# Preparation and node tables in one block, ranks inside tiles in the keys' iterations, and two turned tiles of h loaded ahead of the places between the nets

## The edit

The two first blocks become one, `prepare`. x is loaded by tiles, the weights net by net between them; the one-hots of all destinations and the counts come ahead of the first node tile, the one-hots by two comparisons in bf16 for each group. The look-up's table is split into two bf16 halves, with two matmuls for each tile in place of one in fp32; the scan, the start and the look-ups stand in tiles 0 to 9. `in_tile` and `finish` go: the comparison inside tiles is now `rank` in the keys' iterations (rows of destinations loaded there by SyncE), `places` adds it to the looked-up start, and `place_sums` makes the rows of the sums between the nets. The first edge rows are loaded by `prepare`. Between the nets two tiles of hT are loaded ahead of the places, and two parts of h instead of four stand ahead of the turned ends.

```diff
 class Ranks:
-    ONE_HOTS = [(0, 1, 2), (3, 4, 5), (6, 7, 8), (9,), (), (), (), (), (), ()]
-    LOOKUPS = [NONE] * 6 + [((0,), (1,), ()), ((2,), (3,), (4,)), ((5,), (6,), ()), ((7,), (8,), (9,))]
-    IN_TILE = [NONE] * 6 + [((0,), (1,), ()), ((2,), (3,), (4,)), ((5,), (6,), ()), ((7,), (8,), (9,))]
+    # in prepare: LOOKUPS = [(), (), (), (0,), (1,), (2,), (3, 4), (5,), (6, 7), (8, 9)]
...
     def one_hots(self, dve, g):
-        (two comparisons, a difference, a sum and a multiply-add in fp32)
+        for to, of, width in ((self.high, self.high_b, self.HIGH), (self.low, self.low_b, self.LOW)):
+            dve.tensor_tensor(to[:, tiles, :], of[:, tiles].unsqueeze(2).to_broadcast([P, self.BANK, width]),
+                              self.count[:, 0:width].unsqueeze(1).to_broadcast([P, self.BANK, width]), ALU.is_equal)
...
     def copy_counts(self, act, g):
-        act.activation(self.counts[:, :, self.group(g)].rearrange("h l t -> h t l"),
-                       self.pB[g % 2][0:self.HIGH, :].rearrange("h (t l) -> h t l", l=self.LOW), ACT.Copy)
+        act.activation(self.counts[:, :, self.group(g)],
+                       self.pC[g % 2][0:self.HIGH, :].rearrange("h (t l) -> h l t", l=self.LOW), ACT.Copy)
...
     def look_up(self, pe, g):
         for k in range(first, first + self.TURNS):
+            pe.wait_ge(self.turn_ready, k + 1)
             if k + 1 < self.GROUPS * self.TURNS:
                 self.turn(pe, k + 1)
-            pe.wait_ge(self.turn_ready, k + 1)
             for t in range(self.TURN):
-                pe.matmul(self.pL[...], self.turned[k % 2][:, t, :], base[:, :, k * self.TURN + t], start=True, stop=True)
+                pe.matmul(to, self.turned[k % 2][:, t, :], self.base_hi[:, :, k * self.TURN + t], start=True, stop=False)
+                mm = pe.matmul(to, self.turned[k % 2][:, t, :], self.base_lo[:, :, k * self.TURN + t], start=False, stop=True)
...
+def prepare(nc, w, keep, dram):
...
+        def _(act):                       # ScalarE
+            for g in range(EARLY):        # EARLY = 4
+                ranks.copy_counts(act, g)
+            act.wait_ge(small_in, 7 * 16)
+            centre("q")
+            roots(0)
+            for g in range(EARLY, Ranks.GROUPS):
+                ranks.copy_counts(act, g)
+            copy_hT(0)
+            centre("k")
+            roots(1)
+            centre("v")
+            for n in range(T):
+                squares(n)
+                (copy_turned for the look-ups of n)
+                if n + 1 < T:
+                    copy_hT(n + 1)
+                copy_qT(n)
...
+        def _(pe):                        # TensorE
+            for g in range(Ranks.GROUPS):
+                ranks.count_group(pe, g)
+            turn_h(0)
+            for n in range(T):
+                first_layer(n, "q")
+                if n:
+                    second_layer(n - 1)
+                first_layer(n, "k")
+                for g in LOOKUPS[n]:
+                    ranks.look_up(pe, g)
+                if n + 1 < T:
+                    turn_h(n + 1)
+                first_layer(n, "v")
+                turn_query(n)
+            second_layer(T - 1)
...
 def edges(nc, w, keep, late, dram):
...                                       # VectorE
+            def rank(i, s, net, t):
+                if t == 0:
+                    take_destinations(i, s, net)
+                dve.scalar_tensor_tensor(out=equal[s][:, t, :], in0=drow[s][:, t, :], scalar=dcol[s][:, t:t + 1], in1=earlier[:, :],
+                                         op0=ALU.is_equal, op1=ALU.mult, accum_out=rank_of[s][:, t:t + 1])
+            def places(i, s, net):
+                dve.tensor_copy(keep.in_rank[:, tiles], rank_of[s][:, :])
+                dve.tensor_tensor(keep.place_i[0:EDGE_ROWS, tiles], keep.found[0:EDGE_ROWS, tiles], rank_of[s][0:EDGE_ROWS, :], ALU.add)
...
                 if t == 1:
                     each_of("v", compare, at(1), 0)
+                    each_of("k", rank, at(1), 0)
                 if t == 2:
                     each_of("v", compare, at(1), 1)
+                    each_of("k", rank, at(1), 1)
                     each_of("v", compare, at(1), 2)
+                    each_of("k", rank, at(1), 2)
                 if t == 3:
                     each_of("v", compare, at(1), 3)
+                    each_of("k", rank, at(1), 3)
+                    each_of("k", places, at(1))
...                                       # SyncE, between the nets
+                for n in range(2):
+                    load_hT(n)
                 for t in range(SUPER):
                     sp.wait_ge(out_done[t], 16 * SUPERS)
                 sp.dma_start(place, dram.logits.rearrange("(p j) f -> p j f", p=P)).then_inc(place_in, 16)
-                for n in range(SUPER):
+                for n in range(2, SUPER):
                     load_hT(n)
...                                       # TensorE, between the nets
-                for n in range(4):
+                for n in range(2):
                     part_of_h(n)
                 (ends turned)
-                part_of_h(4)
+                part_of_h(2)
                 (carry turned)
-                for n in range(5, T):
+                for n in range(3, T):
                     part_of_h(n)
```

More of the change, by code:

```diff
@@ new lines, in look_up @@
+            mm.then_inc(self.looked, 1)
+def prepare(nc, w, keep, dram):
+    with ExitStack() as ctx:
+        m = Memory(nc, ctx, "prep")
+        R, T = NODE_ROWS, NODE_TILES
+        EARLY = 4
+        HALVES = (slice(0, EARLY), slice(EARLY, T))
+        LOOKUPS = [(), (), (), (0,), (1,), (2,), (3, 4), (5,), (6, 7), (8, 9)]
+        ZERO_AT = (5, 7)
+        nets = "qkv"
+        x = m.sb("x", [R, T, D])
+        b1 = {n: m.sb(f"b1_{n}", [P, D]) for n in nets}
+        b2q = m.sb("b2q", [P, D])
+        b2k = m.sb("b2k", [P, D])
+        be_q = m.sb("be_q", [P, KC])
+        g_q = m.sb("g_q", [P, KC])
+        w2q = m.sb("w2q", [P, KC, D])
+        w1_hi = {n: m.sb(f"w1_hi_{n}", [P, KC, D], F32R) for n in nets}
+        w1_lo = {n: m.sb(f"w1_lo_{n}", [P, KC, D], F32R) for n in nets}
+        less_mean = {n: m.sb(f"less_mean_{n}", [P, KC + 2]) for n in nets}
+        scratch = m.sb("scratch", [P, D], BF16)
+        flag = m.sb("flag", [P, EDGE_TILES])
+        fill = m.sb("fill", [P, EDGE_TILES])
+        stats = m.sb("stats", [R, T, 6])
+        mv = m.sb("mv", [R, T, 2])
+        var = m.sb("var", [R, T])
+        root = m.sb("root", [R, T])
+        rstd = m.sb("rstd", [R, T])
+        tmp = m.sb("tmp", [R, T])
@@ L573, in node_tables @@
         q_row = [m.sb(f"q_row{b}", [R, Q_W]) for b in range(2)]
-        q_bias = m.sb("q_bias", [R, D])
-        pT = m.ps("pT")
-        pF = {net: m.ps(f"pF_{net}") for net in "kvq"}
-        pQ = m.ps("pQ")
-        ranks = Ranks(m, keep, dram)
-        zero = m.sb("zero", [P, SUM_W // 2])
-        zero_ready = m.sem("zero_ready")
-        zeroed = m.sem("zeroed")
-        w2_loaded = m.sem("w2_loaded")
-        own = m.sem("dve_own")
+        q_bias = first
+        zero = m.sb("zero", [P, SUM_W // 2])
+        pH = m.ps("pH")
+        pN = m.ps("pN")
+        pF = {n: m.ps(f"pF_{n}") for n in nets}
+        pQ = m.ps("pQ")
+        pR = m.ps("pR")
+        pL = m.ps("pL")
+        ranks = Ranks(m, keep, [pR, pQ], pL)
+        room, room_b = ranks.room[0], ranks.room[1][:, :].bitcast(F32)
+        whole = {n: of.rearrange("p (r f) -> p r f", r=KC) for n, of in
+                 (("q", room[:, 0:KC * D]), ("k", room[:, KC * D:2 * KC * D]), ("v", room_b[:, 0:KC * D]))}
+        whole_e = {"v": room[:, 2 * KC * D:2 * KC * D + D], "k": room_b[:, KC * D:KC * D + D]}
+        rows_i = q_norm[0:HALF, 0:4 * EDGE_ROWS].bitcast(I32).rearrange("t (h i p) -> t h i p", h=2, i=2)
+        rows = ranks.picked[0:HALF, :, :].rearrange("t b l -> t (b l)").rearrange("t (h i p) -> t h i p", h=2, i=2)
+        pad_i = first[0:HALF, 0:2 * P].bitcast(I32).rearrange("t (h p) -> t h p", h=2)
+        x_in = [m.sem(f"x_in{n}") for n in range(T)]
+        w1_in = {n: m.sem(f"w1_in_{n}") for n in nets}
+        w2_in = m.sem("w2_in")
+        small_in = m.sem("small_in")
+        idx_in = m.sem("idx_in")
+        consts = m.sem("consts")
+        pool_own = m.sem("pool_own")
+        own = m.sem("own")
+        rows_ready = m.sem("rows_ready")
+        rows_turned = m.sem("rows_turned")
+        rows_taken = m.sem("rows_taken")
+        rows_stored = m.sem("rows_stored")
+        var_ready = m.sem("var_ready")
+        root_ready = m.sem("root_ready")
+        summed = m.sem("summed")
+        mean_ready = m.sem("mean_ready")
+        rounded = {n: m.sem(f"rounded_{n}") for n in nets}
+        split = {n: m.sem(f"split_{n}") for n in nets}
         h_ready = m.sem("h_ready")
@@ L607, in _, with load_x, load_w1 @@
         def _(sp):
-            sp.dma_start(w2q[:, :, :], w["hq_W2"].rearrange("(r p) n -> p r n", p=P)).then_inc(w2_loaded, 16)
+            def load_x(n):
```

(160 more changed lines are left out.)

660 lines of the change are left out of this document (268 added, 392 removed).

## The program it belongs to

```python
h = layernorm(x)
kv_in = concat([h[src], edge_feat])               # 512 + 128 features
k = mlp_k(kv_in); v = mlp_v(kv_in)                # mlp: relu(ln(x @ W1 + b1) * g + be) @ W2 + b2
q = mlp_q(h)
logits = sum(q[dst] * k, per head) / sqrt(32)     # 16 heads
mx = segment_max(logits, dst)                     # per destination node
ex = exp(logits - mx[dst])
alpha = ex / segment_sum(ex, dst)[dst]
out = segment_sum(alpha * v, dst)
x = x + (mlp_out(concat([out, h])) + h)           # then x + expert layer of layernorm(x)
```

## Baseline

| | us |
|---|---|
| median of 3 runs | 2148.91 (2143.18 to 2152.24) |
| profiled execution, its own time | 2157.74 |
| its span | 2156.0 |
| TensorE matmul busy | 1890.1 (88%) |
| VectorE busy | 1427.7 (66%) |
| ScalarE busy | 1158.7 (54%) |
| mean granted clock of TensorE | 0.934 |

### Profiler output for the unedited kernel

How to read it: one execution, slowest core, us unless ns; L and a number is a source line. 1 busy time by engine, 2 the same in 40 slices (tenths; PEclk the granted TensorE clock), 3 DMA queues, 4 the chain that set the end, 5 groups by cost and what they waited for, 6 DMA issues and landing times. The chain is left out here.

```text
span 2156.0 us, 35503 instructions
## 1 busy us (share of the span) xinstructions
PE 1890.1 (88%) x8866; PEld 1455.7 (68%) x8866; DVE 1427.7 (66%) x3316; ACT 1158.7 (54%) x2207; POOL 1209.5 (56%) x1098
## 2 busy tenths in 40 slices
PE   0678994999999999999799999999999999478592
PEld 0456663788888888888358888788887878335361
DVE  3767554677777777777567777777777777257422
ACT  2342222666666666668246677676666666234220
POOL 0000112677777777777228788788887786433121
PEclk9987785999999999999899999999999999789697
DMA  5422333755555655655447777777777778545133
GB/s 145 152 75 84 90 102 91 227 170 153 176 172 152 173 175 152 173 176 157 152 109 133 146 150 144 131 144 146 147 146 150 140 137 200 108 139 171 49 118 120
DMA packets 207414, 306.09 MB, mean 142 GB/s; under 512 B 60207, under 2 KB 117775, under 8 KB 206963
## 3 DMA queue, kind: packets, MB, share of 16 engines
q0 software_dynamic: 77840, 194.90, 38.8%
q1 hardware_dynamic: 126003, 105.52, 17.3%
q10 hardware_dynamic: 3504, 4.88, 0.7%
HBM read 217.83 MB, written 86.89 MB: 141 GB/s over the span
## 5 line engine op out<-in xcount | busy, mean ns | idle before, releaser
L1620 PE MATMUL edges_pL<-edges_w_hi,edges_hid_hi 128*128 128x512 f32 x1280 | 529.2, 413 | 7.0 <-DVE edges_hid_lo L1410 6.9
L1622 PE MATMUL edges_pL<-edges_w_hi,edges_hid_lo 128*128 128x512 f32 x1280 | 508.2, 397 | 0.0
L1621 PE MATMUL edges_pL<-edges_w_lo,edges_hid_hi 128*128 128x512 f32 x1280 | 507.1, 396 | 0.0
L1178 POOL DMA_INDIRECT sums<-edges_wide,edges_out_at x160 | 271.6, 1697 | 78.7 <-issue 36.5
L1620 PEld LDWEIGHTS edges_pL<-edges_w_hi,edges_hid_hi 128*128 128x128 f32 x1280 | 241.6, 189 | 58.3 <-DVE edges_hid_lo L1410 9.4
L1622 PEld LDWEIGHTS edges_pL<-edges_w_hi,edges_hid_lo 128*128 128x128 f32 x1280 | 241.8, 189 | 58.1
L1621 PEld LDWEIGHTS edges_pL<-edges_w_lo,edges_hid_hi 128*128 128x128 f32 x1280 | 243.0, 190 | 47.9
L1410 DVE TENSOR_TENSOR edges_hid_lo<-edges_hid,edges_hid_hi 128x1024 fp32r<-128x1024 f32 x160 | 196.0, 1225 | 102.8 <-ACT edges_hid_hi L1263 102.1
L1381 DVE TENSOR_TENSOR edges_first<-edges_pF,edges_table 128x512 f32<-128x512 f32 x320 | 218.5, 683 | 30.8 <-PE edges_pF L1592 12.3
L1233 ACT ACTIVATE edges_square<-edges_first 128x512 bf16<-128x512 f32 x320 | 199.3, 623 | 52.1 <-DVE edges_first L1381 51.0
L1144 POOL DMA_INDIRECT edges_table<-first_layer_k,edges_src_at x160 | 187.4, 1171 | 69.6 <-issue 54.2
(11 more groups left out here) (393 smaller groups left out, 3603.6 us busy)
## 6 DMA issues: line engine op xcount, KB each, us to landing
edges_ef<-in_edge_attr SPq DMA_DIRECT2D x80, 250.0 KB
tokens<-edges_weighted SPq DMA_DIRECT2D x40, 260.0 KB
node_drow<-dst_rows POOLq DMA_DIRECT2D x40, 256.0 KB, 3.6
edges_drow<-dst_rows SPq DMA_DIRECT2D x40, 256.0 KB, 6.8
sums<-node_zero SPq DMA_DIRECT2D x2, 2992.0 KB
outp_sums<-sums SPq DMA_DIRECT2D x20, 265.6 KB
expert_out<-ffn_y SPq DMA_DIRECT2D x17, 256.0 KB
late_room<-in_L_ffn_W SPq DMA_DIRECT2D x8, 512.0 KB, 12.0
```

What stands on the lines that cost most here:

```text
L1178: pool.indirect_dma_start(out=dram.sums[t % SUM_TABLES], out_offset=where, in_=sum_out[:, t, :], in_offset=None, compute_op=ALU.add).then_ ...
L1620: pe.matmul(pL[t % 2][:, :], hi, w2_hi[:, c, :], start=(c == 0), stop=False)
L1621: pe.matmul(pL[t % 2][:, :], hi, w2_lo[:, c, :], start=False, stop=False)
L1622: mm = pe.matmul(pL[t % 2][:, :], lo, w2_hi[:, c, :], start=False, stop=(c == KC - 1))
```

## Timing with the edit

Faster: a run takes 3.3% less time than it did.

The changed kernel takes 2077.77 us (2076.17 to 2080.15, four runs) against 2150.57 us of the kernel before in the same runs: 0.9667 of the time, 95% interval 0.9639 to 0.9695, some 72 us less. The execution of the kernel before that was profiled (2157.74 us) lies 7 us above that median, so the two traces differ by more, 2156.0 to 2078.4 us.

A forecast was written before the change was run, and what follows sets the result against it. The prediction took TensorE as busy for most of the node tables and nearly all of the keys' stage. From 2149 us it took 58, 3 and 8 us off and added 5, giving 2085 us, range 2048 to 2125.

The forecast's parts named there:

- The node tables end at 287 us, 58 us earlier: Node tables: first tile at about 62 us, ten tiles of 16 us, 54 us of look-ups, 10 us of remaining waits.
- 16 us for each of ten tiles: Node tables: each tile taken at the 16 us that TensorE works in the first six tiles before the change.
- The look-ups' pace, estimated at 1.35 us a block: Node tables: 40 turned blocks stay, each 1.35 us with 0.58 us of ScalarE copy, transposes and handovers, so 54 us.
- What goes is the comparisons of 46.7 us, with 28.2 us of waits, and 55.5 us of fp32 matmuls: Node tables: VectorE's comparisons and waits for broadcast rows leave; the look-up's fp32 matmuls become bf16 pairs.
- counting moves into idle time: Before the node tables: counting moves to the time in which TensorE stood idle until 64.44 us.
- The first tile starts at 62 us, held up by the copies of the counts: Start of node tables: ScalarE's count copies, now ahead of the weights' centring, may delay the first tile, to about 62 us.
- The small sums save 3 us: After the last node tile: the small sums there save 3 us.
- the early edge rows 8 us: Start of the edges: early-loaded rows bring the first gather, which waited 11.68 us for indices, forward by some 8 us.
- The comparisons cost 5 us in the keys: Keys' stage: comparisons add 55 to 68 us on VectorE, mostly in its gaps; a loss of 5 us is taken.
- The rival, 80 us of delay in the split of the hidden rows: Keys: in-order VectorE delays the split 2 us in each of 40 iterations, giving 2160 us; only overall slower chance given, 0.06.
- No gain between the nets: Between the nets: two tiles of h run early, but TensorE waits for row ends and seven tiles follow; no gain.

## Afterwards

### Why the forecast of 2085 us was near, and which of its steps failed

The main cause: the counting and ranking of the edges inside the node tables became cheaper and left them. With all of it put back into the node tiles, in its old forms, the kernel took 0.9975 of the time of before, where the changed kernel takes 0.9667 to 0.9669: 66 us of the 71 to 72 us hang on it. Some of them, 10 us at most, may belong to the one PSUM bank that the look-ups of that run kept from the changed kernel. Parts of the 66 us, by what they cost when put back: ranks inside tiles and fp32 look-ups together 29 us (15 us and 23 us alone); the place of one-hots, counts and look-ups 11 us; the old forms of the one-hots and of the counts' copies 24 us, read from two traces. That is 64 us; a sum this close is partly luck, as each part is known to a few us only.

The forecast was of a gain of 64 us, 2048 to 2125 us, and 2077.77 us lies in it. Its steps, one by one:

- *The node tables end at 287 us, 58 us earlier.* They end at 262 to 269 us; between the two profiled executions the last query store moved by 76.8 us. The direction and the stage were right, and the term was too small by a quarter. Of the sum behind it, a first tile at 62 us and 16 us for each of ten tiles, both parts were too long. Two tiles were to be done at 94 us and were at 82 to 84 us. The other eight with the look-ups and waits were to take 192 us and took 179 to 185 us. The 16 us were TensorE's busy time in the kernel before, at a granted clock of 0.87. With the look-ups moved to the last four tiles, tiles 4 and 5 took 12.6 us each, all of it TensorE's work at a granted clock of 1.00. The look-ups' pace, estimated at 1.35 us a block, was near: 1.14 us at the full clock and 1.51 us at the lower.
- *What goes is the comparisons of 46.7 us, with 28.2 us of waits, and 55.5 us of fp32 matmuls.* This names work that goes, but none of it is worth its busy time. The comparisons were worth 15 us, the form of the look-ups 23 us, both together 29 us, as they stood in the same tiles and hid in each other in part. And the forecast gave no price to the rows that mattered as much: the one-hots' five VectorE operations (31.7 us in the four large ones) and the copies of the counts at 2.59 us each (23.0 us); with them tiles 1 to 4 of the kernel before took 19 to 23 us each. It said only that counting moves into idle time.
- *The first tile starts at 62 us, held up by the copies of the counts.* It started at 36 us: a copy took 0.59 us in the new layout, and only the first net's weights stood ahead of it. With the first tile held back to 52 us, until all weights were ready, the kernel took 2076.5 us, within the spread of the changed kernel's runs (2076.2 to 2080.2 us). In both, TensorE waits in tile 1 for VectorE, whose scan of 10.8 us ends at 72 to 73 us; so tile 2 comes at 84 us, and the 15.5 us of lead are gone there. With one-hots, counts and scan moved into the tiles, the scan into tile 4, tile 2 came at 75 us. The early start of TensorE was no gain.
- *The small sums save 3 us, the early edge rows 8 us.* Of the 11 us, 1.3 us came. From the last query store to the start of the edge block it was 5.7 us before and is 6.9 us now, as the block ends when that store has landed, and the sums had stood in its shadow. From there to the first second-layer matmul it was 34.9 us and is 32.4 us, so 2.5 us. The first gather did come forward, from 19.0 us after the last query store to 13.1 us, but it was not what the rest waited for. The edge rows are there, and TensorE turns them at once, but ScalarE takes the weights first, in its order, and waited 19.00 us for their load. The timeline after:

```profile
275.54 1.09 PE L1651 MATMUL edges_pF<-keep_ident,keep_ef 128*128 128x128 f32 x4 [9.22 <-PEq L100]
...
281.57 1.91 ACT L1366 ACTIVATE edges_w_hi<-edges_hid 128x2048 fp32r<-128x2048 f32 x1 [19.00 <-DMA edges_hid<-in_L_gnn_hk_W]
281.76 1.10 POOL L1137 DMA_INDIRECT edges_table<-first_layer_k,edges_src_at  x1 [277.93 <-DMA edges_src_at<-keep_src_i]
...
286.54 0.79 PE L1642 MATMUL edges_pF<-keep_w1e_hi_k,edges_efT_hi 128*128 128x512 f32 x1 [9.91 <-DVE edges_efT_lo L1376]
```

- *The comparisons cost 5 us in the keys.* From the first second-layer matmul on they cost nothing that shows: the stage is 650.3 us against 651.7 us, with 53 us more of VectorE in its gaps. What they cost stands ahead of it, about 2 us or a little more: with the ranks in the keys TensorE waited 4.8 to 8.2 us for the third load of edge rows, and 3.0 to 3.4 us with them put back into the node tables. The rival, 80 us of delay in the split of the hidden rows, did not come.
- *No gain between the nets.* Right in its reason, TensorE waiting for the ends and then seven parts of h still to do, but it is a loss: 72.5 us for 68.5 us in the two traces. With this stretch alone put back it was 69.1 us and the kernel took 2068.67 us. TensorE's idle time grew by 3.5 us, from 9.68 to 13.22 us. The first part of h after it ran at the lower clock, 2.06 and 5.41 us, but so it did before (2.07 and 5.46 us), so that is no part of the loss.

The errors went both ways, by the two traces: 19 us too little for the node tables (76.8 in place of 58), 6 us of loss in the keys too many, 10 us too much for the small sums and the start of the edges, and 4 us of loss not seen between the nets. That the sum came so near is partly luck, as these errors cancel each other in part.

### What to carry to other kernels

Price a stage's side work by what stands in the same tile on the engines that share its order: the parts of this change were worth 15, 23, 11 and 24 us, and none equals its busy time. An early start of one engine is worth what the next engine's list lets through; here 15.5 us of lead were gone two tiles later. Where an engine waits between two fixed events, work moved ahead of the wait helps only if enough is left to fill it.

### What the runs showed of the hardware

- The copy of 40x512 counts from PSUM to bf16 took 2.59 us with the writes 320 bytes apart (one count of each tile to a row of 160) and 0.59 us with 16 neighbours at a time, although its reads from PSUM are then 128 bytes apart. In the run with the old layout put back the copies took 2.61 and 2.63 us. The Trainium skill, page "SBUF — State Buffer", section "Door 1: The DMA port swizzle", says that SBUF has lines of 16 bytes and that each access to a new line pays; the two copies agree with that in direction.
- A TensorE listed as busy did not keep its clock in the look-ups: with them in fp32 it was busy for 144.26 of 150.8 us from tile 5 to the last query store, at a granted clock of 0.75, and within a group of look-ups the pace falls from the upper level, 2.4 GHz, to the lower, 1.2 GHz. The last four tiles of the kernel before were granted 0.71, the last 69 us of the node tables after 0.83. A block of look-ups takes 1.32 us in fp32 and 1.14 us as bf16 pairs at the upper level, 2.35 us and 1.51 us at the lower.
- After 13.22 us of idle time between the nets TensorE was granted 0.50, the lower level, from 990 to 996 us, and 1.00 from 998.4 us on; the part of h in between took 7.5 us in place of 4.8. The Trainium skill, page "TensorE: Matmul & The Clock Gate", part 1, says that "the default state is throttled, and activity releases the throttle"; the trace agrees at this place. In the look-ups above, the clock fell while TensorE was listed as busy, and there the measurement decides.
